# One small DMA added between ScalarE's first two weight loads

## The chip, the cores and the metric

The kernel runs on the 8 cores of one Trainium2 chip. Each core works on one element of the batch of 8, with its own copy of all inputs in DRAM; nothing passes between the cores. The time is in device microseconds, and it is the time of the slowest of the 8 cores.

## The reference

Two blocks follow each other. In the first, x is 256 tokens by 512 features for a batch element; three projections, a softmax attention over the 256 tokens, a two-layer perceptron of width 2048 with exact GELU, a one-hot row, a second perceptron over the 1024 joined features, and a clip:

```python
q, k, v = x @ Wq, x @ Wk, x @ Wv
attn = softmax(q @ k.T * V ** -0.5)
attn_out = attn @ v @ Wp + bp
cms_out = gelu(attn_out @ cW1 + cb1) @ cW2 + cb2 + target_embed
modifier = gelu(concat([attn_out, cms_out]) @ mW1 + mb1) @ mW2 + mb2
out = clip(x + cms_out + modifier, 0.0, 1.0)
```

The second block is an adapter chosen by the element's role: down to 256 features, GELU, up to 512, added to its input, and a layer normalisation with the role's gamma and beta.

## The kernel before

Tokens lie along the free dimension and features along the partitions, so x comes in as four blocks of 128 features by 256 tokens (`xT`, 128 KB each). Every product is done in pairs: a 32-bit operand is split into a high part (a copy rounded to the matrix type, made by ScalarE, line 266) and a low part (the difference, made by VectorE, line 372), and TensorE runs three matmuls for each product, high by high, high by low and low by high (lines 535 to 537).

All weights are cut into units of 128 partitions by 2048 values, 1 MB each. There are 24 units ahead of the adapter: four of the attention (Wq, Wk, Wv, Wp), eight of the first perceptron and twelve of the second. A unit goes from DRAM into one of 6 slots of `raw`, is split into one of 5 slots of `w_hi` and `w_lo`, and is then used. The first two units, Wq and Wk, lie in a DRAM tensor of their own, `front_weights`, because they are loaded in finer pieces: unit 0 in five pieces of 128, 128, 256, 256 and 256 KB, unit 1 in four pieces of 256 KB. Each piece is contiguous in DRAM and has a semaphore of its own (`unit0_in0` and so on); `load_piece` (lines 197 to 202) issues one. I number the pieces from 0.

The order of the head is written out by hand. SP's queue gets x block 0, piece 2 of unit 0, x block 1, piece 3, x block 2, piece 4, x block 3, the four pieces of unit 1, then unit 2, the bias columns and the code and role tags (128 rows of 8 bytes), and from then on one unit after the other as slots come free. ScalarE's queue gets pieces 0 and 1 of unit 0, and these two are its only DMAs. Behind them ScalarE waits for a tile of zeros, runs one small activation with its table load (line 285), and then makes the high parts in order: piece 0, piece 1, then for each further block of x the block and its weight piece, then the pieces of unit 1.

TensorE first runs 13 matmuls on zeros (line 552). The Q projection (lines 561 and 564) then goes block by block of x: for block 0 two matmuls need piece 0 and two need piece 1, then come the low parts. The K projection follows (line 535 on, by way of `projected`), then scores, V, softmax, attention and the perceptrons. GpSimd makes constants at the start and gathers the adapter's rows late.

Of the kernel before, what the change touches and what calls it, by code (L numbers as in the profile page):

```python
# [12 lines left out]
P = 128  # L13
# [8 lines left out]
FINE = 2  # L22
# [6 lines left out]
DMA = 16  # L29
# [13 lines left out]
def build_program():  # L43
    F32, F32R, I32 = mybir.dt.float32, mybir.dt.float32r, mybir.dt.int32
# [4 lines left out]
    front = nc.dram_tensor("front_weights", [FINE, P * UNIT], F32, kind="ExternalInput").ap()  # L49
# [3 lines left out]
    adapters = nc.dram_tensor("adapters", [R * P, UNIT], F32, kind="ExternalInput").ap()  # L53
    downs = nc.dram_tensor("down_bias", [R * P, KC], F32, kind="ExternalInput").ap()
    norms = nc.dram_tensor("norm_rows", [R, 3 * V], F32, kind="ExternalInput").ap()
    out = nc.dram_tensor("out", [T, V], F32, kind="ExternalOutput").ap()
    out_v = out.rearrange("(q p) v -> q p v", p=P)

# [3 lines left out]
    def sb(name, shape, dt):  # L62
        size = 4
        for n in shape[1:]:
            size *= n
        at = top[0]
        top[0] += (size + 31) // 32 * 32
        assert top[0] <= nc.sbuf_usable_end, (name, top[0])
        return nc.alloc_sbuf_tensor_at(name, shape, dt, offset=at)
# [47 lines left out]
    AH = sb("adapter_hidden_pair", [P, KC, 2, T], F32R)  # L117
    norm = sb("norm", [P, 3, V], F32)
    up = sb("b_up_pair", [P, V], F32R)

    with ExitStack() as es:  # L121
        bank = [es.enter_context(nc.psum_tensor(f"bank{i}", [P, V], F32)) for i in range(8)]

        def sem(name):
            return es.enter_context(nc.semaphore(name))
# [5 lines left out]
        fine_in = [[sem(f"unit{u}_in{j}") for j in range(len(EDGES[u]) - 1)] for u in range(FINE)]  # L131
        raw_in = [sem(f"raw_in{i}") for i in range(RAW_SLOTS)]
        cols_sem, tags_sem, down_in, norm_in = sem("cols_in"), sem("tags_in"), sem("down_in"), sem("norm_in")
        adapter_in = sem("adapter_in")
        x_hi = [sem(f"x_hi{k}") for k in range(VC)]
        x_lo, split_hi, split_lo = (sem(n) for n in ("x_lo", "split_hi", "split_lo"))
        const_made, rows_made, zeros_made, consts, row_made = sem("const_made"), sem("rows_made"), sem("zeros_made"), sem("consts"), sem("row_made")
# [55 lines left out]
        def span(u, j):  # L193

            at = slice(EDGES[u][j], EDGES[u][j + 1]) if u < FINE else slice(j * PIECE, (j + 1) * PIECE)
            return at, pieces_before(u) + j + 1

        def load_piece(queue, u, j):

            at, _ = span(u, j)  # L200
            piece = front[u, P * at.start:P * at.stop].rearrange("(p n) -> p n", p=P)
            queue.dma_start(raw[:, u, at], piece).then_inc(fine_in[u][j], DMA)
# [61 lines left out]
        def _(act):  # L264
# [15 lines left out]
                copy(w_hi[:, u % SPLIT_SLOTS, at], raw[:, u % RAW_SLOTS, at], split_hi)  # L280

            load_piece(act, 0, 0)
            load_piece(act, 0, 1)
            act.wait_ge(zeros_made, 1)
            nc.scalar.activation(woken[:, :], zeros[:, 0:1].bitcast(F32), ACT.Copy)
# [84 lines left out]
        def _(dve):  # L370
# [134 lines left out]
            def norm_gamma(q):  # L505
                dve.wait_ge(mv_done, q + 1)
                for _, at in PARTS[q]:
                    nc.vector.scalar_tensor_tensor(gam[:, q, at], bank[Y_BANK[q]][:, at], mv[:, q, 0:1], norm[:, 0, at],  # L508
                                                   ALU.subtract, ALU.mult).then_inc(yg_done, 1)
# [280 lines left out]
```

## Time and profile before

| | |
|---|---|
| median of 3 runs | 170.2 us (169.62 to 170.84) |
| the profiled execution's own time | 170.35 us |
| its span, slowest core | 168.6 us |
| spans of the 8 cores | 166.6 to 168.6 us |
| TensorE busy | 157.7 us, 94% |
| VectorE, ScalarE, GpSimd busy | 102.0, 92.8, 8.5 us |
| DMA, over the span | 28.29 MB, mean 168 GB/s |

The span runs from the first to the last instruction of a core; the own time of an execution has some 1.7 us more, which lie around the span. A busy share is an average over stages that have different limits. The span cut into 40 slices of 4.2 us shows TensorE at 9 tenths or more in all slices but the first two (6 and 3) and the last two; the rate of the DMA engines is 97 GB/s in the first slice, 231 in the second and over 300 in the next seven. The granted clock of TensorE averages 0.985 to 0.996 over the span on the eight cores.

### The profile page before, as it was taken

To read this page: it belongs to the slowest core of one execution; us is meant where nothing else is said; L and a number is where in the kernel's file an instruction comes from. 1 tells how busy PE (TensorE), PEld (TensorE's weight loads), DVE (VectorE), ACT (ScalarE), POOL (GpSimd) and SP (SyncE) were. 2 spreads that over 40 slices of the span, in tenths; PEclk is the share of its full clock that TensorE was granted. 3 is DMA by queue.
4 is the path that set the end of the run, shared out by engine and by line. 5 is a ranking of instruction groups with operands and counts; after the bars stand their busy time and mean duration, and the time that the engine had idled before them with its cause. 6 is when DMAs were issued, how large, how long until landed. Compare 5 with 4: busy or idle time off the path is not lost.

```text
span 168.6 us, 3515 instructions; the slowest of 8 cores (166.6 to 168.6 us)
## 1 busy us (share of the span) xinstructions
PE 157.7 (94%) x1247; PEld 154.7 (92%) x1247; DVE 102.0 (60%) x164; ACT 92.8 (55%) x161; POOL 8.5 (5%) x19
## 2 busy tenths in 40 slices
PE   6399999999999999999999999999999999999940
PEld 6299997899999999999999999999999999999920
DVE  2286676895699655555569296317661676168264
ACT  3275746567999475756265695416661766123300
POOL 2000000000000000000000000282000000000021
PEclk9999999999999999999999999999999999999998
DMA  7799999987469854475342947457000000000003
GB/s 97 231 312 322 343 346 332 342 305 249 161 225 326 286 202 132 167 251 185 120 198 56 346 144 268 188 235 200 4 0 0 6 0 0 0 4 0 0 2 124
DMA packets 6096, 28.29 MB, mean 168 GB/s; under 512 B 960, under 2 KB 1984, under 8 KB 3136
## 3 DMA queue, kind: packets, MB, share of 16 engines
q1 hardware_dynamic: 5472, 25.98, 45.7%
q0 software_dynamic: 320, 1.84, 3.3%
q10 hardware_dynamic: 288, 0.26, 0.8%
q8 instruction: 10, 0.16, 0.4%
q14 instruction: 6, 0.05, 0.1%
HBM read 27.55 MB, written 0.52 MB: 166 GB/s over the span
## 4 chain that ended last, share of the span: by engine, by line
PE 89%; DMA 3%; DVE 3%; issue 2%; ACT 1%; DVEq 1%; ACTq 0%
PE bank L535 27%; PE bank L536 27%; PE bank L537 27%; DMA raw<-front_weights 3%; PE bank L561 3%; PE bank L564 2%; PE bank L713 1%; DVE ln_stats L499 1%; PE bank L731 1%; DVE w_lo L372 1%; DVE y_gamma L508 1%; DVEq L121 0%; PE bank L607 0%; ACT v_pair L266 0%; PE bank L737 0%
## 5 line engine op out<-in xcount | busy, mean ns | idle before, releaser
L372 DVE TENSOR_TENSOR w_lo<-raw,w_hi 128x1024 fp32r<-128x1024 f32 (+2 forms) x55 | 60.7, 1126 | 16.6 <-ACT w_hi L266 15.3
L266 ACT ACTIVATE w_hi<-raw 128x1024 fp32r<-128x1024 f32 (+2 forms) x55 | 52.6, 982 | 5.0 <-DMA raw<-front_weights 4.0
L536 PE MATMUL bank<-attn_pair,w_hi 128*128 128x256 f32 x128 | 36.1, 282 | 0.0
L537 PE MATMUL bank<-attn_pair,w_lo 128*128 128x256 f32 x128 | 36.1, 282 | 0.0
L535 PE MATMUL bank<-attn_pair,w_hi 128*128 128x256 f32 x128 | 36.1, 282 | 0.0
L535 PE MATMUL bank<-hidden_pair,w_hi 128*128 128x256 f32 x128 | 36.0, 281 | 0.0
L536 PE MATMUL bank<-hidden_pair,w_hi 128*128 128x256 f32 x128 | 36.0, 281 | 0.0
L537 PE MATMUL bank<-hidden_pair,w_lo 128*128 128x256 f32 x128 | 35.9, 281 | 0.0
L341 ACT ACTIVATE hidden_pair<-bank,cols 128x256 fp32r<-128x256 f32 x32 | 15.4, 481 | 35.9 <-PE bank L537 35.9
L372 DVE TENSOR_TENSOR hidden_pair<-hidden,hidden_pair 128x256 fp32r<-128x256 f32 x32 | 14.0, 439 | 29.4 <-ACT hidden L342 29.4
L537 PEld LDWEIGHTS bank<-attn_pair,w_lo 128*128 128x128 f32 x128 | 24.4, 191 | 0.0
L536 PEld LDWEIGHTS bank<-attn_pair,w_hi 128*128 128x128 f32 x128 | 24.4, 191 | 0.0
L535 PEld LDWEIGHTS bank<-attn_pair,w_hi 128*128 128x128 f32 x128 | 24.4, 190 | 0.0
L537 PEld LDWEIGHTS bank<-hidden_pair,w_lo 128*128 128x128 f32 x128 | 24.2, 189 | 0.0
L536 PEld LDWEIGHTS bank<-hidden_pair,w_hi 128*128 128x128 f32 x128 | 24.2, 189 | 0.0
L535 PEld LDWEIGHTS bank<-hidden_pair,w_hi 128*128 128x128 f32 x128 | 24.1, 188 | 0.0
L536 PE MATMUL bank<-cms_pair,w_hi 128*128 128x256 f32 x72 | 20.3, 282 | 0.0
L535 PE MATMUL bank<-cms_pair,w_hi 128*128 128x256 f32 x72 | 20.3, 281 | 0.0
L537 PE MATMUL bank<-cms_pair,w_lo 128*128 128x256 f32 x72 | 20.1, 279 | 0.0
L342 ACT ACTIVATE hidden<-bank,cols 128x256 f32<-128x256 f32 x32 | 15.3, 479 | 0.0
L537 PEld LDWEIGHTS bank<-cms_pair,w_lo 128*128 128x128 f32 x72 | 13.6, 190 | 0.0
L535 PEld LDWEIGHTS bank<-cms_pair,w_hi 128*128 128x128 f32 x72 | 13.6, 189 | 0.0
(112 smaller groups left out, 191.8 us busy)
## 6 DMA issues: line engine op xcount, KB each, us to landing
raw<-weights SPq DMA_DIRECT2D x22, 1024.0 KB, 5.5
raw<-front_weights SPq DMA_DIRECT2D x7, 256.0 KB, 7.0
x<-xT SPq DMA_DIRECT2D x4, 128.0 KB, 6.0
raw<-front_weights ACTq DMA_DIRECT2D x2, 128.0 KB, 4.3
out<-result SPq DMA_DIRECT2D x1, 256.0 KB, 2.0
out<-result SPq DMA_DIRECT2D x2, 128.0 KB, 1.8
cols<-bias_cols SPq DMA_DIRECT2D x1, 22.0 KB, 10.2
tags<-code_role SPq DMA_DIRECT2D x1, 1.0 KB, 9.8
```

The costliest lines, as they stand in the source:

```text
L266: nc.scalar.activation(dst, src, ACT.Copy, **more).then_inc(done, 1)
L341: nc.scalar.activation(HP[:, s % H_SLOTS, 0, :], src, ACT.Gelu, bias=bias)
L342: nc.scalar.activation(hid[:, s % 4, :], src, ACT.Gelu, bias=bias).then_inc(act_done, 1)
L372: nc.vector.tensor_tensor(dst, src, part.bitcast(F32), ALU.subtract).then_inc(done, 1)
L499: nc.vector.bn_stats(stats[:, q, :], bank[Y_BANK[q]][:, :]).then_inc(st_done, 1)
L508: nc.vector.scalar_tensor_tensor(gam[:, q, at], bank[Y_BANK[q]][:, at], mv[:, q, 0:1], norm[:, 0, at], ALU.subtract, ALU.mult).then_inc(yg ...
L535: mm(dst, w[0], a[0], start=first, stop=False)
L536: mm(dst, w[0], a[1], start=False, stop=False)
L537: return mm(dst, w[1], a[0], start=False, stop=last)
L561: mm(tokens(Q_BANK[f]), weight(0, k * V + f * P, P)[0], pair(XP, k)[i], start=k == 0 and i == 0, stop=False)
L564: m = mm(tokens(Q_BANK[f]), weight(0, k * V + f * P, P)[1], pair(XP, k)[0], start=False, stop=k == VC - 1)
L713: mm(bank[Y_BANK[q]][:, f * P:(f + 1) * P], ZP[:, f, 1 - i, q * P:(q + 1) * P], ident_r[:, :], start=False, stop=False)
```

## The change

ScalarE issues one DMA more, between its loads of piece 0 and piece 1 of unit 0. Its source is `front_weights` seen as 128 rows of 4096 values, 64 for each of the two units, of which it takes the first 2 values of each: 8 bytes at places that lie 16 KB apart, over all of the 2 MB of the two units. Its target is a new tile `touched` of 2 values in each of 128 partitions, which nothing reads. It raises a new semaphore, `touched_in`, that nothing waits for. All else stays as it was.

```diff
+    touch = front.rearrange("u (a n) -> (u a) n", a=P // FINE)[:, 0:2]
...
     up = sb("b_up_pair", [P, V], F32R)
+    touched = sb("touched", [P, 2], F32)
...
-        adapter_in = sem("adapter_in")
+        adapter_in, touched_in = sem("adapter_in"), sem("touched_in")
...
             load_piece(act, 0, 0)
+            act.dma_start(touched[:, :], touch).then_inc(touched_in, DMA)
             load_piece(act, 0, 1)
             act.wait_ge(zeros_made, 1)
             nc.scalar.activation(woken[:, :], zeros[:, 0:1].bitcast(F32), ACT.Copy)
```

## Rows read from the trace of the kernel before

**Rows 1.** Span (first to last instruction) and mean granted clock of four cores.
```profile
core 0: 168.5 us, clock 0.996
...
core 4: 167.3 us, clock 0.985
...
core 6: 168.6 us, clock 0.996
core 7: 166.7 us, clock 0.990
```

**Rows 2.** Chain of waits, core 6, its head: start us, us, what.
```profile
1.06 0.41 ACTq L202
1.50 5.78 DMA raw<-front_weights
7.37 0.42 ACT w_hi L266
```

**Rows 3.** Timeline, core 6: start us, us, engine line op out<-in [idle before <-releaser].
```profile
1.06 0.90 ACTq L202 DMA_DIRECT2D raw<-front_weights  x2
...
1.52 0.42 SPq L202 DMA_DIRECT2D raw<-front_weights  x1
...
2.05 1.28 ACT L285 ACT_TABLE_LOAD   x1 [2.05 <-DVE zeros L380]
...
3.34 0.20 ACT L285 ACTIVATE woken<-zeros 128x1 f32<-128x1 f32 x1
...
4.04 0.42 ACT L266 ACTIVATE w_hi<-raw 128x256 fp32r<-128x256 f32 x1 [0.49 <-DMA raw<-front_weights]
...
7.37 0.42 ACT L266 ACTIVATE w_hi<-raw 128x256 fp32r<-128x256 f32 x1 [2.91 <-DMA raw<-front_weights]
...
7.93 1.62 PE L561 MATMUL bank<-x_pair,w_hi 128*128 128x256 f32 x6 [2.56 <-ACT w_hi L266]
...
16.05 0.28 PE L535 MATMUL bank<-x_pair,w_hi 128*128 128x256 f32 x1
```

**Rows 4.** Timeline, core 7, the same stretch.
```profile
5.14 0.42 ACT L266 ACTIVATE w_hi<-raw 128x256 fp32r<-128x256 f32 x1 [0.52 <-DMA raw<-front_weights]
...
5.70 1.62 PE L561 MATMUL bank<-x_pair,w_hi 128*128 128x256 f32 x6 [0.17 <-ACT w_hi L266]
...
6.65 0.42 ACT L266 ACTIVATE x_pair<-x 128x256 fp32r<-128x256 f32 x1 [1.10 <-DMA x<-xT]
...
13.08 0.28 PE L535 MATMUL bank<-x_pair,w_hi 128*128 128x256 f32 x1
```

**Rows 5.** Timeline, core 0: the copy of piece 1 and the first K matmul.
```profile
7.29 0.42 ACT L266 ACTIVATE w_hi<-raw 128x256 fp32r<-128x256 f32 x1 [2.64 <-DMA raw<-front_weights]
...
15.90 0.28 PE L535 MATMUL bank<-x_pair,w_hi 128*128 128x256 f32 x1
```

**Rows 6.** Windows, core 6: stretch, us, busy by engine, PEclk, DMA share, GB/s.
```profile
3.00:4.00 1.00, 1.00 (x7) 1.00 (x6) 0.31 (x3) 0.54 (x2) 0.00 (x0) 1.00 1.69 233
4.00:5.00 1.00, 1.00 (x6) 0.85 (x5) 0.90 (x3) 0.42 (x1) 0.00 (x0) 1.00 0.53 19
```

**Rows 7.** Windows, core 7.
```profile
3.00:4.00 1.00, 1.00 (x7) 1.00 (x6) 0.20 (x3) 0.53 (x2) 0.00 (x0) 1.00 1.08 389
4.00:5.00 1.00, 0.96 (x5) 0.70 (x5) 0.90 (x3) 0.42 (x1) 0.00 (x0) 1.00 1.28 209
5.00:6.00 1.00, 0.83 (x3) 0.57 (x4) 0.50 (x2) 0.42 (x1) 0.00 (x0) 1.00 0.92 113
```

**Rows 8.** Core 6, bias columns and tags: timeline, then issues (KB, us to landing).
```profile
7.57 0.53 SPq L219 DMA_DIRECT2D cols<-bias_cols  x1
...
8.14 0.65 SPq L220 DMA_DIRECT2D tags<-code_role  x1
...
cols<-bias_cols SPq DMA_DIRECT2D x1, 22.0 KB, 10.2
tags<-code_role SPq DMA_DIRECT2D x1, 1.0 KB, 9.8
```

## The prediction, made before the changed kernel ran

> **What bounds the kernel now.** I read four views in this order: spans by core, the chain of waits of the slowest core, the timelines of the first 16 us on several cores, and the DMA rate in short windows of the same stretch. The page of the profile comes first of all: the matrix engine is busy for 94% of the span, and its slices show 9 tenths everywhere but in the first two slices and the last two. So there is little to win between 20 and 160 us; what a DMA at the head can move is the head.
>
> The spans lie between 166.6 and 168.6 us, and the two slowest cores, 6 and 0, stand over a microsecond behind the third, core 4 [rows 1]. The chain of core 6 says where its head goes: ScalarE's issue, then one transfer of a front weight piece that takes 5.78 us from 1.50 to 7.28, then the copy at 7.37, then the matmuls [rows 2]. That transfer is the second 128 KB piece of the first unit, which I call piece 1; the change puts its new DMA just ahead of it, in the same queue. On core 6 ScalarE sat idle 2.91 us for it, and the matmuls behind it began at 7.93, which is 2.56 us of idle TensorE; the K projection began at 16.05 [rows 3]. On core 7 the same copy ran at 5.14 after 0.52 us of idle time, the matmuls at 5.70, the K projection at 13.08 [rows 4]. Core 0 looks like core 6: copy at 7.29, K at 15.90 [rows 5]. So the kernel's time, which is that of the slowest core, is set by how late piece 1 lands there.
>
> How much of a delay at the head reaches the end can be read from the two cores: K starts 2.97 us apart (16.05 less 13.08), the spans end 1.94 us apart by the listed 168.6 and 166.7, so about 0.65 of it arrives. The rest is taken up by waits that an early core meets later.
>
> Why piece 1 is late stands in the windows. On core 6 the DMA engines delivered 233 GB/s from 3 to 4 us and then 19 GB/s from 4 to 5 [rows 6]: everything in flight stood still, not one queue. Core 7 ran at 389 GB/s from 3 to 4, kept 209 from 4 to 5 and dipped to 113 from 5 to 6 [rows 7]. There the dip fell after piece 1 had landed, on the second block of x, which ScalarE copied only at 6.65 after 1.10 us of idle time [rows 4], and TensorE still had work. Both cores have the dip; they differ in what it catches.
>
> **The change part by part.** Nothing is removed. Added are one tile of 8 bytes a partition, one semaphore that nobody waits for, and one DMA of 1 KB on ScalarE's queue between pieces 0 and 1. The tile is allocated last and moves no other; I cost tile and semaphore at nothing.
>
> *The issue.* ScalarE's two issues take 0.90 us together, 0.45 each [rows 3]. The nearest row for an issue of the new shape (128 rows of 8 bytes) is that of the tags on SP, 0.65 us [rows 8]. So the issue of piece 1 and ScalarE's work behind it move by 0.45 to 0.65 us. Of that work the table load goes from 2.05 to about 2.5 and the small activation from 3.34 to about 3.8, ending at 4.0 with its 0.20 us. The first copy began at 4.04, after 0.49 us of idle time [rows 3]: the cover is just long enough at 0.45, and 0.16 us short at 0.65, which would cost that on a path that then waits for piece 1 anyway. Nothing, then.
>
> *Piece 1.* This is the term that counts. From below: the data of piece 1 wait their turn behind piece 0 in the same ring, so a later issue may be hidden and only the new packets count. The tags are such a transfer, right behind the bias columns in one ring: issued at 7.57 and 8.14, landing after 10.2 and 9.8 us, so at 17.8 and 17.9 [rows 8]. 128 rows of 8 bytes thus took at most 0.2 us of the ring. From above: the whole issue, 0.45 to 0.65 us. A second way to an upper value: SP's piece 2 has 128 rows of 2 KB and is in flight at the same time; if each of the 128 small packets lets one such row pass, piece 1 waits for 256 KB at the 389 GB/s of rows 7, which is 0.67 us. The Trainium skill, "DMA: Bandwidth & Descriptors", section on queues, rings and completion order, states just that: each DMA engine goes round the queues that have work, a packet at a time, so that small packets cost a turn each. By that rule the term is 0.67 us; no row here shows an 8-byte transfer against another queue, and the tags had none beside them. I take 0.45 us, between 0.2 and 0.67 and nearest to the issue row, since piece 1's own turn is served right after the issues.
>
> *To the end.* Times 0.65 this is 0.3 us (0.1 to 0.45). Where a stall of the kind on core 6 holds everything until a moment of its own, the delay before it is hidden and less than 0.3 remains. The work beside it, SP's pieces and x, moves 1 KB later at most: nothing; they may even gain the turn that piece 1 gives up.
>
> *Piece 1's successor.* If piece 1 became early on core 6, the next late thing would be x's second block, as on core 7.
>
> **The sum** is +0.3 us on the profiled execution, whose time is 170.35 us (span 168.6 and 1.7 around it): 170.65. The median of the runs shown is 170.2, 0.15 lower, so I forecast **170.5 us**. Own range of this case: 170.0 to 170.9, with the spread of the runs (169.62 to 170.84) in mind.
>
> **Rivals.**
>
> *The touch takes the stall away (26%).* The new reads go to 128 places 16 KB apart over the 2 MB that the front pieces are read from. If the standstill is the price of the first read of some region and not of its time, these reads pay it ahead of the big ones. For it: the dip exists on both cores, and later slices carry 300 GB/s with no such hole. Against it: SP issues piece 2 at 1.52 [rows 3], ahead of the touch at about 1.5 to 2.0, so the touch is not ahead of what stood still on core 6; x's second block, which no touched place covers, waited on core 7; and both first transfers, equally fresh, came through. Price: cores 6 and 0 fall to the level of the others, so that core 4 with 167.3 sets the time: 1.3 us less, 168.9 us; at best the level of core 7, 1.9 us less, 168.3 us.
>
> *The touch is caught itself, and piece 1 with it (20%), slower.* Piece 1 is the queue's next entry behind 128 scattered reads. If these stand still as rows 6 show for the bulk, piece 1 cannot pass them; it starts late and then meets the dip that other cores see from 5 to 6. The difference between a piece 1 that missed the dip and one that met it is 7.37 less 5.14, 2.2 us. Once more on core 6, with a 0.65 share, is 1.45 us: 171.7; with all of it arriving, because no slack is left on so late a core, 172.4. It decides from the point where piece 1 is copied later than about 9.0 us on the slowest core. For it: piece 1 is already last in the chain [rows 2]. Against: small packets are little data, and the standstill seems to be one per core.
>
> *No effect that reaches the end (6%).* The stall ends when it ends, and piece 1 lands at 7.3 as before: 170.2 us. This would also hold if the DMA were only an issue slot.
>
> The forecast itself has 48%.
>
> **Numbers.** 1% is 1.7 us, about what a measurement of this kernel can tell from no change. Faster by more needs nearly the best end of the first rival: two thirds of its 26%, as other executions may have worse heads than this one, makes 0.17. Slower by more: 0.14 of the 20%, and 0.02 for a forecast case gone to its upper ends, 0.16. Within 1%: 0.67. The range takes the first rival to its best end and the slower one to a little above the lower of its two prices: 168.4 to 171.9.
>
> **What would show it.** The two issues of ScalarE become three, about 1.35 us long, and the table load begins at 2.5. The first copy stays at 4.0 to 4.3. On a core whose piece 1 came well (copy at 5.14) the copy comes at 5.3 to 5.8: this is the step of 0.45. If it comes at 5.2, the small packets and the issue were hidden; if past 6.5, the touch held it. On the slow cores the copy stays at 7.3 to 7.9; if all eight copy before 6.3, the touch took the stall away. The window from 4 to 6 us tells the same: a rate that no longer falls under 150 GB/s on any core speaks for the first rival. Between 20 us and the end nothing should move. What would make the forecast wrong above all is that I take the standstill as untouched by 1 KB of reads, and its cause is not in the rows.

## The result and the profile after

The changed kernel takes 171.04 us (median of 20 runs), the kernel before 170.2 us (20 runs). The ratio is 1.0054 with a 95% interval of 1.004 to 1.0068: 0.8 to 0.9 us slower, clear of the noise and under 1%. The ratio is over the fast executions; one in twenty of each kernel was slow, at about 188 us. The forecast was 170.5 us with a range of 168.4 to 171.9, which holds the result; but the loss is nearly three times the 0.3 us of the sum. The profiled execution took 171.49 us against 170.35.

Spans and granted clock of the changed kernel's cores, which answer to [rows 1]:

```profile
core 1: 169.8 us, clock 0.966
...
core 4: 166.5 us, clock 0.994
core 5: 169.0 us, clock 0.994
core 6: 169.3 us, clock 0.967
core 7: 167.6 us, clock 0.984
```

The shortest span is as before (166.5 us, before 166.6); the long ones are longer, and four lie past 168.6 us, the longest before. The chain of waits of the slowest core, core 1, the longest pieces of its head (start us, us, what), answers to [rows 2]:

```profile
1.99 6.88 DMA raw<-front_weights
...
9.51 1.62 PE bank L564 x6
```

The same transfer leads the chain, issued at 1.99 in place of 1.50 and 6.88 us under way in place of 5.78. Core 1's timeline (start us, us, engine line op, idle before) against [rows 3]:

```profile
1.06 0.41 ACTq L204 DMA_DIRECT2D raw<-front_weights  x1
1.51 0.45 ACTq L285 DMA_DIRECT2D touched<-front_weights  x1
...
1.99 0.45 ACTq L204 DMA_DIRECT2D raw<-front_weights  x1
...
2.53 1.28 ACT L288 ACT_TABLE_LOAD   x1 [2.53 <-issue]
...
3.98 0.42 ACT L268 ACTIVATE w_hi<-raw 128x256 fp32r<-128x256 f32 x1
...
8.95 0.42 ACT L268 ACTIVATE w_hi<-raw 128x256 fp32r<-128x256 f32 x1 [4.54 <-DMA raw<-front_weights]
...
9.51 1.62 PE L564 MATMUL bank<-x_pair,w_hi 128*128 128x256 f32 x6 [4.38 <-ACT w_hi L268]
```

The three issues, the table load at 2.53 and a first copy at 3.98 are as forecast. Then ScalarE stands idle 4.54 us for piece 1. Core 7, which in [rows 4] copied piece 1 at 5.14 after 0.52 us, now reads:

```profile
4.52 0.42 ACT L268 ACTIVATE w_hi<-raw 128x256 fp32r<-128x256 f32 x1 [0.50 <-DMA raw<-front_weights]
...
7.59 0.42 ACT L268 ACTIVATE w_hi<-raw 128x256 fp32r<-128x256 f32 x1 [2.66 <-DMA raw<-front_weights]
```

What is in the two queues at that time shows in the DMA view of core 7 from 3.6 to 4.1 us (packets, MB, share of 16 engines; q1 is SP's, q10 ScalarE's), first before, then after:

```profile
q1 hardware_dynamic: 66, 0.13, 65.1%
q10 hardware_dynamic: 69, 0.07, 39.2%
```

```profile
q1 hardware_dynamic: 90, 0.16, 83.7%
q10 hardware_dynamic: 77, 0.02, 16.1%
```

Before, ScalarE's queue moves 0.07 MB of piece 1 in this half microsecond; after, much the same number of packets carries 0.02 MB. Of these 77 packets 54 are 8-byte ones, and the 0.02 MB are the last rows of piece 0; piece 1 has not begun. The windows of core 1 show the standstill that follows (stretch, us, busy by engine, PEclk, DMA share, GB/s), as in [rows 6]:

```profile
3.00:4.00 1.00, 1.00 (x7) 1.00 (x6) 0.39 (x3) 0.99 (x3) 0.00 (x0) 1.00 1.07 320
4.00:5.00 1.00, 1.00 (x6) 0.84 (x5) 0.86 (x3) 0.40 (x2) 0.00 (x0) 1.00 0.78 111
5.00:6.00 1.00, 0.13 (x2) 0.00 (x0) 0.00 (x0) 0.00 (x0) 0.00 (x0) 1.00 0.81 158
...
8.00:9.00 1.00, 0.00 (x0) 0.00 (x0) 0.00 (x0) 0.06 (x1) 0.00 (x0) 0.60 1.05 299
9.00:10.00 1.00, 0.49 (x2) 0.53 (x3) 0.54 (x2) 1.00 (x3) 0.00 (x0) 0.50 1.10 306
...
14.00:15.00 1.00, 1.00 (x7) 1.00 (x7) 1.00 (x2) 0.98 (x2) 0.00 (x0) 0.50 0.94 306
15.00:16.00 1.00, 1.00 (x10) 1.00 (x10) 0.84 (x3) 0.63 (x1) 0.00 (x0) 0.99 0.98 296
```

The rate falls from 320 to 111 and 158 GB/s; on the same core before the change it fell from 386 to 194 and 160. Over the eight cores the mean from 4 to 5 and from 5 to 6 us is 159 and 139 GB/s, before 188 and 173. The touch removed nothing of the standstill.

The start of piece 1's copy on all eight cores (us), from their timelines, is the number that the rest turns on:

| core | 0 | 1 | 2 | 3 | 4 | 5 | 6 | 7 | mean |
|---|---|---|---|---|---|---|---|---|---|
| before | 7.29 | 6.22 | 7.16 | 5.14 | 7.22 | 5.23 | 7.37 | 5.14 | 6.35 |
| changed | 6.79 | 8.95 | 7.16 | 7.78 | 6.31 | 8.75 | 8.35 | 7.59 | 7.71 |

Before, cores 3, 5 and 7 copied piece 1 by 5.3 us, ahead of the lowest rates; now no core does before 6.3. Which cores these are changes from one execution to the next. A late copy does not always come with a deep fall in the rate: before, cores 2 and 4 copied at 7.16 and 7.22 while their rate stayed at 219 GB/s or more from 4 to 7 us; there the data of piece 1 began only at 4.19 and 4.58 us. The mean is 1.36 us later, the mean start of the first K matmul 1.23 us later (14.55 to 15.78), the mean span 0.72 us longer (167.40 to 168.12).

### The profile page after: what moved, and what is told of

Its sections match the earlier page's. It is cut to its first block, busy times and chain, and to the rows that moved or that the text cites. A ratio compares the mean times of both kernels' runs of the same rounds, so it can differ in the third digit from the quotient of the medians.

```text
span 169.8 us, 3516 instructions; the slowest of 8 cores (166.5 to 169.8 us)
## 1 busy us (share of the span) xinstructions
PE 157.2 (93%) x1247; PEld 154.5 (91%) x1247; DVE 101.9 (60%) x164; ACT 92.7 (55%) x161; POOL 8.6 (5%) x19
## 4 chain that ended last, share of the span: by engine, by line
PE 90%; DMA 4%; DVE 2%; issue 2%; ACTq 1%; DVEq 1%; ACT 0%
PE bank L538 28%; PE bank L539 27%; PE bank L540 27%; DMA raw<-front_weights 4%; PE bank L564 3%; PE bank L567 2%; PE bank L716 1%; DVE ln_stats L502 1%; PE bank L734 1%; DVE y_gamma L511 1%; DVEq L123 0%; PE bank L740 0%; PE bank L711 0%; ACTq L285 0%; PE bank L610 0%
```

## The experiments

Three things come with the added DMA: it reads scattered fresh places, it has 128 packets, and it stands ahead of piece 1, which is issued 0.48 us later and is third in its queue. The theories give the loss (or a hidden gain) to one of them. Each kernel ran in turns with the kernel before on the same chip; where nothing else is said a ratio comes from five rounds of such turns. Means over the eight cores are of one profiled execution each: they scatter more than the ratios do.

| kernel | ratio to before, 95% | mean copy of piece 1 | mean first K matmul |
|---|---|---|---|
| before | 1 | 6.35 | 14.55 |
| changed | 1.0054 (1.004 to 1.0068) | 7.71 | 15.78 |
| one near KB | 1.0065 (1.0048 to 1.0083) | 7.99 | 16.06 |
| wait, no DMA | 0.9989 (0.9975 to 1.0003) | 6.37 | 14.90 |
| behind piece 1 | 1.0007 (0.999 to 1.0024) | 6.45 | 15.44 |
| ahead of piece 0 | 1.0039 (1.0023 to 1.0055) | 8.22 | 16.35 |
| 64 rows | 1.0066 (1.0047 to 1.0085) | 8.70 | 16.95 |
| 16 rows, 3 rounds | 1.0041 (1.0016 to 1.0065) | 7.70 | 15.82 |
| on SP's queue | 0.9988 (0.9964 to 1.0013) | 5.09 | 14.62 |
| x block 1 first | 0.9936 (0.9911 to 0.996) | 5.67 | 14.77 |
| x block 1 first, and the DMA | 1.005 (1.0027 to 1.0074) | 8.48 | 16.56 |
| pieces 0 and 1 joined | 0.9933 (0.9907 to 0.9959) | 4.76 (joined) | 13.72 |
| joined, x block 1 first | 0.9937 (0.9909 to 0.9965) | 4.98 (joined) | 13.71 |

### Does it matter what is read?

```diff
-    touch = front.rearrange("u (a n) -> (u a) n", a=P // FINE)[:, 0:2]
+    touch = front[0, 0:P * 2].rearrange("(p n) -> p n", p=P)
```

> The extra DMA keeps its 128 packets of 8 bytes, its place and its issue, but reads one contiguous KB at the start of piece 0 in place of 128 places over 2 MB. Theory A (place in the queue and later issue push piece 1 into the standstill; what is read does not matter): as the changed kernel, ratio 1.003 to 1.008, mean start of piece 1's copy over the cores 7.3 to 8.1 us (before 6.35, changed 7.7). Theory B (the scattered reads to fresh places stand still themselves and hold piece 1): back to 0.998 to 1.002, mean copy 6.3 to 6.8 us. Theory C (scattered reads do warm something, and the loss hides a gain): slower than the changed kernel, ratio above 1.008.

Measured 1.0065, mean copy 7.99 us: as slow as the changed kernel, within the two intervals. Reading one KB that piece 0 reads anyway costs what reading 128 fresh places costs, so the scattered reads do not hold the queue, and no gain that they might hide shows. Theory B falls, and so does C as it was stated (above 1.008).

### The later issue alone

```diff
             load_piece(act, 0, 0)
+            act.wait_ge(zeros_made, 1)
             load_piece(act, 0, 1)
```

> The kernel before, with ScalarE waiting for the tile of zeros between the issues of pieces 0 and 1 instead of issuing a DMA: piece 1 is issued about 0.5 us later (2.0 in place of 1.5), nothing else is added. Theory A in its issue form (the later issue alone does it): ratio 1.003 to 1.008, mean copy of piece 1 at 7.3 to 8.1 us. Theory A in its queue form (the 128 packets' turns do it) or theory B: ratio 0.998 to 1.002, mean copy 6.3 to 6.9 us.

This run did not do what it was meant to. The zeros are there at 1.46 us (VectorE's memset, 1.19 and 0.27 us long), before ScalarE's first issue is over, so piece 1 was issued 0.06 us later and not 0.5. Its 0.9989 and 6.37 us are those of the kernel before run once more, and say nothing on the later issue. They do show how far single profiles differ: the mean first K matmul is 14.90 here and 14.55 there.

### The DMA behind piece 1, and ahead of piece 0

```diff
             load_piece(act, 0, 0)
-            act.dma_start(touched[:, :], touch).then_inc(touched_in, DMA)
             load_piece(act, 0, 1)
+            act.dma_start(touched[:, :], touch).then_inc(touched_in, DMA)
```

> The same scattered DMA, issued behind piece 1 instead of ahead of it (a wait for its semaphore is added at the very end, where it has long landed). Theories A and B: piece 1 is as before, ratio 0.998 to 1.002, mean copy 6.3 to 6.6 us. Theory C (reading the places helps once it does not push piece 1): faster, ratio 0.990 to 0.997, and the blocks of x and the pieces after it land earlier.

1.0007 and 6.45 us: where it does not stand ahead of piece 1 the DMA costs nothing that can be measured. This kernel has the added tile and semaphore too, so these cost nothing that can be measured either. Its mean first K matmul of 15.44 us is late all the same; it is of one execution that took 170.86 us, above this kernel's median of 170.63, and the ratio decides here. The DMA gains nothing either. The standstill is there whole, on core 6 of this kernel:

```profile
3.00:4.00 1.00, 1.00 (x7) 1.00 (x6) 0.19 (x2) 0.99 (x2) 0.00 (x0) 1.00 2.38 236
4.00:5.00 1.00, 0.92 (x6) 0.66 (x5) 0.82 (x3) 0.45 (x2) 0.00 (x0) 1.00 0.12 2
```

Issued first of all:

```diff
+            act.dma_start(touched[:, :], touch).then_inc(touched_in, DMA)
             load_piece(act, 0, 0)
-            act.dma_start(touched[:, :], touch).then_inc(touched_in, DMA)
             load_piece(act, 0, 1)
```

> The same scattered DMA, issued ahead of piece 0, so it is the first entry of ScalarE's queue. Pieces 0 and 1 are both issued 0.45 us later. Theory A: piece 0 lands 0.2 to 0.5 us later and piece 1 is as late as in the changed kernel, ratio 1.003 to 1.010. Theory B: the DMA's own landing takes over 3 us from its issue and piece 0 with it, ratio above 1.008. Theory C (it warms the places): the standstill between 4 and 6 us is gone on all cores, mean copy of piece 1 below 5.8 us, ratio below 0.997.

1.0039, and a surprise in size: piece 0's copy starts at 6.26 us in the mean (before 4.51), since now its tail is caught too, and piece 1's at 8.22. The DMA itself had landed at 3.78 in the mean, 2.7 us after its issue, so theory B fails here as well. All 128 places had been read by then, ahead of pieces 1, 3 and 4 and of unit 1, and the standstill came all the same: the mean rates from 4 to 5 and from 5 to 6 us were 113 and 116 GB/s, before 188 and 173. That is the end of the warming rival for the places that it named; x and the later weights were read ahead in no run.

### How many packets?

```diff
-            act.dma_start(touched[:, :], touch).then_inc(touched_in, DMA)
+            act.dma_start(touched[0:64, :], touch[0:64, :]).then_inc(touched_in, DMA)
```

> The changed kernel's DMA cut to 64 rows of 8 bytes (half the packets; a wait for its semaphore at the very end). Turns theory (each small packet in ScalarE's ring lets one 2 KB packet of piece 2 pass, and the lost time puts piece 1 into the standstill): piece 1's data begin 0.4 us later than before instead of 0.8; mean copy of piece 1 6.7 to 7.3 us (before 6.35, changed 7.7), ratio 1.001 to 1.004. Threshold rival (any DMA between the two loads costs the whole, whatever its size): mean copy 7.5 to 8.0 us, ratio 1.004 to 1.008.

1.0066 and 8.70 us: not less than with 128 rows, and the copy later than either theory had it. The test is muddied: this form takes longer to issue (0.53 us, and 0.58 for piece 1 behind it on core 7, with piece 1 issued at 2.09), and its small packets began 0.35 us later than those of the changed kernel. A cleaner dose is one packet per DMA engine, the same line with `[0:16, :]`:

> The changed kernel's DMA cut to 16 rows of 8 bytes, issued at the same place by ScalarE. Turns theory: one small packet per DMA engine costs one turn, some 0.1 us; mean copy 6.3 to 6.8 us, ratio 0.998 to 1.003. Rival (after the run with 64 rows, which cost as much as 128): any second transfer between the pieces costs the whole, by its own descriptor work or its completion; mean copy 7.5 us or more, ratio 1.004 to 1.008.

1.0041 and 7.70 us. An eighth of the packets moves the mean copy as far as all of them, and the intervals do not tell the two ratios apart; the turns theory said 6.3 to 6.8. Its profile shows why. ScalarE's issues and the copy of piece 1 on core 6:

```profile
1.06 0.41 ACTq L204 DMA_DIRECT2D raw<-front_weights  x1
1.50 0.45 ACTq L286 DMA_DIRECT2D touched<-front_weights  x1
1.99 0.44 ACTq L204 DMA_DIRECT2D raw<-front_weights  x1
...
7.59 0.42 ACT L269 ACTIVATE w_hi<-raw 128x256 fp32r<-128x256 f32 x1 [2.63 <-DMA raw<-front_weights]
```

and its queues from 4.05 to 4.5 us, then from 4.5 to 5.0:

```profile
q1 hardware_dynamic: 26, 0.03, 32.7%
q10 hardware_dynamic: 1, 0.00, 0.1%
```

```profile
q1 hardware_dynamic: 90, 0.10, 98.2%
q10 hardware_dynamic: 47, 0.05, 45.3%
```

The small packets are through, piece 1's issue ended at 2.43, and still ScalarE's queue has one packet in 0.45 us; piece 1 comes only after 4.5. SP's queue has no more than a third of the engines' time in these 0.45 us, so it does not take all the turns; I read this as piece 1 not being in the queue yet. Over the eight cores the first packet of piece 1 starts at 3.75 us in the mean before the change, 4.39 with 128 small packets and 4.47 with 16, and with the DMA ahead of it on this queue it starts before 4.1 on no core as long as SP's order is the old one. (On five of the eight cores with 16 packets piece 0 itself was late, its last packet starting at 3.99 to 4.36; on the other three, core 6 among them, it was not, and piece 1 still began at 4.21 to 4.55.)

### The same DMA on SP's queue

```diff
                 sp.dma_start(x[:, k, :], xT[k]).then_inc(x_in[k], DMA)
+                if k == 0:
+                    sp.dma_start(touched[:, :], touch).then_inc(touched_in, DMA)
```

> The same DMA of 128 scattered rows of 8 bytes, issued by SP between x block 0 and piece 2 instead of by ScalarE between pieces 0 and 1 (a wait for its semaphore at the very end); every SP issue behind it comes 0.45 us later. If the loss is the place ahead of piece 1 in its own ring: piece 1 keeps its landing or gains, since the small packets take turns with it instead of 2 KB rows; mean copy of piece 1 5.2 to 6.3 us, piece 2 lands later than in the kernel before, ratio 0.995 to 1.003. If 128 small packets anywhere in the first traffic slow or hold all of it: mean copy 7 us or more, ratio 1.004 to 1.010.

0.9988, with piece 1 copied at 5.09 us in the mean, on no core later than 5.64. The 128 packets start between 3.14 and 3.87 us in the mean, in the changed kernel between 3.57 and 4.43, now in the other queue, and piece 1 gains 1.26 us by the mean; piece 2 pays (it lands at 7.26, before 6.08), and the time stays. Piece 2, now third in SP's queue, issued at 1.97 and behind the same 128 packets, starts its data at 3.65 in the mean (3.48 to 3.76); piece 1, third in ScalarE's queue in the changed kernel and issued at 1.98, starts at 4.39. Core 6 has a deep standstill, from 4 to 5 us, and does not mind it. Its window, then ScalarE's first copies on its timeline:

```profile
4.00:5.00 1.00, 0.94 (x5) 0.67 (x4) 0.84 (x3) 0.78 (x2) 0.00 (x0) 1.00 0.06 23
```

```profile
4.22 0.79 ACT L271 ACTIVATE w_hi<-raw 128x256 fp32r<-128x256 f32 x2 [0.68 <-DMA raw<-front_weights]
```

Both copies, pieces 0 and 1, ran at 4.22 to 5.0: piece 1 had landed when the rate fell to 23 GB/s.

### Piece 1 beside smaller rows, without and with the DMA

```diff
-            for k in range(VC):
-                sp.dma_start(x[:, k, :], xT[k]).then_inc(x_in[k], DMA)
-                if k + 2 < len(fine_in[0]):
-                    load_piece(sp, 0, k + 2)
+            for k in range(2):
+                sp.dma_start(x[:, k, :], xT[k]).then_inc(x_in[k], DMA)
+            load_piece(sp, 0, 2)
+            load_piece(sp, 0, 3)
+            sp.dma_start(x[:, 2, :], xT[2]).then_inc(x_in[2], DMA)
+            load_piece(sp, 0, 4)
+            sp.dma_start(x[:, 3, :], xT[3]).then_inc(x_in[3], DMA)
```

> The kernel before with SP's order changed: x block 1 (rows of 1 KB) ahead of piece 2 (rows of 2 KB); no extra DMA. Turns theory: piece 1 shares its turns with 1 KB rows, so it ends about 0.3 us earlier (8 turns by some 40 ns) and meets the standstill on fewer cores: mean copy 5.4 to 6.1 us, ratio 0.994 to 0.999. Rival (the standstill does not care what is in flight, and the order only trades piece 1 against piece 2): mean copy 6.2 to 6.5 us, ratio 0.998 to 1.003.

0.9936, faster than the kernel before, mean copy 5.67 us (range of the cores 4.81 to 6.47). With rows of half the size beside it, piece 1's first packet starts at 3.66 us in the mean (before 3.75) and its last at 4.77 (before 5.76), ahead of most of the standstill. Now the added DMA on top of that order:

> The kernel of the run e6_x1_first with the extra DMA of 128 rows of 8 bytes put back between pieces 0 and 1. Turns theory: the small packets now alternate with 1 KB rows, so piece 1's data begin about 0.45 us later than without it (8 turns of 46 + 9 ns), not 0.75 as beside piece 2; ratio to the kernel before 0.999 to 1.004, 0.003 to 0.006 above that of e6_x1_first. Latency rival (the 8-byte reads are slow in themselves): the data begin 0.8 us later here too, ratio 1.004 to 1.009.

1.005, which is 0.011 above the same order without it; the mean copy goes from 5.67 to 8.48. The start of piece 1's data moved by 0.54 us (3.66 to 4.20), between the two forecasts of 0.45 and 0.8. The price was about twice the 0.003 to 0.006 that the turns theory gave; the ratio itself lies inside the 1.004 to 1.009 of its rival, whose later start did not come. A copy that moves 2.8 us for half a microsecond fits a price that the standstill sets.

### Does the standstill follow the traffic?

```diff
+            sp.wait_ge(const_made, 7)
             for k in range(VC):
...
+            act.wait_ge(const_made, 7)
             load_piece(act, 0, 0)
```

> The kernel before, with SP and ScalarE waiting for GpSimd's constants, so that all loads start about 1.2 us later (first issue at about 2.3 us). No extra DMA. If the standstill belongs to the traffic (it comes so long after the first packets), it moves to about 5.2 to 6.7 us and the share of cores whose piece 1 is caught stays near 5 of 8; the time is 0.6 to 1.2 us longer. If it belongs to the time since the program's start or to something beside the loads, it stays at 4 to 5.6 us, and piece 1, now in flight at 4.7 to 5.8, is caught on all cores while the rate is high again from 5.6 on.

This kernel has one execution that can be used, of 171.89 us, and no ratio; it lies 1.3 us above the 170.56 of the kernel before beside it, a little more than the 0.6 to 1.2 expected. The loads start at 2.24 us, 1.18 later than before. Core 1's windows:

```profile
4.00:5.00 1.00, 0.71 (x4) 0.42 (x2) 0.00 (x0) 0.70 (x2) 0.00 (x0) 1.00 1.24 287
5.00:6.00 1.00, 0.02 (x1) 0.05 (x1) 0.69 (x3) 0.42 (x1) 0.00 (x0) 1.00 1.63 97
6.00:7.00 1.00, 0.45 (x2) 0.25 (x2) 0.36 (x2) 0.00 (x0) 0.00 (x0) 1.00 0.23 72
7.00:8.00 1.00, 0.00 (x0) 0.00 (x0) 0.00 (x0) 0.00 (x0) 0.00 (x0) 1.00 0.95 259
```

The standstill moved along, to 5 to 7 us, and again caught piece 1 on about half the cores (copies at 9.27, 8.72, 8.52 and 9.07 us on cores 1, 3, 5 and 7, on the others at 7.22 or earlier). Over the eight cores the mean rate is 324 GB/s from 4 to 5 us, then 199, 146 and 149. In this one execution, then, it goes with the loads and not with the time since the program's start. What makes it, none of the runs shows.

### Pieces 0 and 1 in one load

```diff
-EDGES = [[0, V // 2, V, 2 * V, 3 * V, 4 * V], [0, V, 2 * V, 3 * V, 4 * V]]
+EDGES = [[0, V, 2 * V, 3 * V, 4 * V], [0, V, 2 * V, 3 * V, 4 * V]]
...
-            load_piece(act, 0, 1)
...
-            split(0, 1)
...
-                        if i == 0 and (f == 0 or k == 0 and f == VC // 2):
-                            pe.wait_ge(split_hi, span(0, 0 if k == f == 0 else k + 1)[1])
+                        if i == 0 and f == 0:
+                            pe.wait_ge(split_hi, span(0, k)[1])
```

(SP's loop and the other splits are renumbered to suit.)

> The kernel before with pieces 0 and 1 joined: one load of 256 KB in rows of 2 KB, issued by ScalarE first, one split of 512 columns. No extra DMA. Turns theory: 8 packets per engine in the ring in place of 16, so the second half of the data comes in half the turns beside SP's rows; both halves land at about 4.4 us, ahead of the standstill on most cores, the third to sixth matmul start at 5.0 to 5.8 us (mean before about 7), and only the first two start later, by 0.3 to 0.5 us. Ratio 0.990 to 0.997. Rival (the standstill catches the bytes in flight whatever their packets): ratio 0.998 to 1.004.

0.9933: 168.97 us (median). One transfer, the first in its queue, lands in the mean at 4.7 us with all 256 KB, when piece 0 alone landed at 4.4 before. The spans are the even ones that a head without a late piece gives:

```profile
core 0: 167.0 us, clock 0.994
core 1: 166.4 us, clock 0.993
core 2: 167.5 us, clock 0.995
...
core 6: 166.5 us, clock 0.995
```

The gain is not only that the data are earlier. The standstill is later too, with the first issue at the same 1.05 us: the mean rate is 312 GB/s from 4 to 5 us and 118 from 5 to 6 (before 188 and 173). Why it moves, no run shows.

With x block 1 ahead of piece 2 as well:

> The joined piece of the run e11_one_piece and x block 1 ahead of piece 2 as in e6_x1_first. If the two gains come from one cause (piece 1 ahead of the standstill), they do not add: ratio 0.989 to 0.995, at most 0.002 below the better of the two. If they are separate they add: 0.985 to 0.989.

0.9937, no better than the joined piece alone, and the mean first K matmul is the same (13.71 and 13.72). The two gains do not add, as one common cause would have it: the data of piece 1 are in ahead of the standstill. Either version beats both kernels.

## Why the prediction was right, and where it was not

**What bounds the kernel** held: the slowest core's chain still begins with piece 1, and long spans go with a late copy of it (8.95, 8.35, 8.75 on cores 1, 6 and 5 with 169.8, 169.3 and 169.0 us; 6.31 on core 4 with 166.5).

**The issue** held: three issues up to 2.44 us, table load at 2.53, and the first copy at 4.28 in the mean, before 4.51. It was covered. Piece 1 was issued 0.48 us later.

**Piece 1** is the term that was mis-sized. The prediction took 0.45 us; the mean copy moved 1.36 us. Two things lie in this. First, the start of its data moved by 0.64 us, near the upper bound of 0.67. The bound's mechanism, turns, would have been enough: while the 128 small packets of the changed kernel went out, 115 to 162 of the other queue's did, by core. But it was not needed: with 16 packets in place of 128 the start is at 4.47, where turns alone would have left it some 0.1 us later than 3.75. The rule of the Trainium skill, "DMA: Bandwidth & Descriptors", section "Queues, rings and completion order", is that each DMA engine goes round the queues packet by packet. The near equal counts of the two queues agree with it (66 and 69 on core 7 before, 90 and 77 after), but it does not set the price here. That an 8-byte row costs a whole turn was the prediction's own step: the page's packet holds several descriptors. Second, the prediction reasoned that a standstill hides a small delay of what waits behind it. At best that holds for a piece that is already caught. On cores 3, 5 and 7 piece 1 had been ahead, with its last packet starting at about 4.5 us where the rate begins to fall; now it was behind, and the copy moved by 2.64, 3.52 and 2.45 us. That is 8.6 of the 10.9 us that the eight copies moved together. The forecast had this step at 5.3 to 5.8 us for a core whose piece 1 came well; none of these three was under 7.5. A delay next to such an edge costs the edge, not the delay. Core by core this compares one execution with one other, and the five remaining cores moved between 0.9 us earlier and 2.7 us later.

**To the end**, 0.65 was about right: 0.72 us of mean span for 1.23 us of K start is 0.59.

**The sum** of +0.3 us became +0.84 in the medians. The direction was right; the case's own range of 170.0 to 170.9 us was missed by 0.14. The full range holds the result because it had been widened for the rivals, and that is no merit of the 0.45 us.

**The rivals.** The touch that takes the stall away fell, for the reason given against it and more: even ahead of everything it left the standstill. The slower rival was half right. Piece 1 did meet the standstill, but its cause, that the small scattered reads stand still, is wrong: the near KB does the same. Its price of 1.45 us was too high. It was the 2.2 us between an early and a caught copy, put on core 6, which was caught already; most of the loss fell on early cores, which had first to become the slowest. The slowest core after the change is one that had been in between, core 1 (6.22 to 8.95), and core 6 itself moved from 7.37 to 8.35. Core 1's 8.95 us lies just short of the 9.0 that the rival named.

**What stays open.** The runs separate the place ahead of piece 1 in ScalarE's queue from what is read, from the number of packets and from the traffic as such. They do not separate the 0.48 us of later issue from being third in the queue, since the run meant for that did not delay the issue. One row speaks for the place: with the DMA first of all, piece 0, issued at 1.50 as second, starts its data at 3.22 in the mean, 1.7 us behind its issue; by that lag a piece 1 issued at 1.98 would start at 3.7, when its queue falls free anyway, and it starts at 4.4. Two rows speak against a rule of the place alone: the third transfer of SP's queue, behind the same 128 packets and issued at 1.97, starts at 3.65 in the mean, and with x block 1 ahead of piece 2 ScalarE's third starts as early as 3.76 on core 1. So what SP's queue holds seems to have a part in it. None of this is shown.

## What to carry to other kernels

Read where the rate of the first loads falls and which transfer ends just ahead of it on the good cores. A DMA put in front of that one in its queue moved its copy by 1.36 us in the mean here, with 128 packets of 8 bytes and with 16 alike; the same DMA in the other queue or behind it cost nothing that could be measured. Better still, make the first needed data one transfer: joining the two 128 KB pieces gave 0.67%, which agrees with the advice of the Trainium skill, "DMA: Bandwidth & Descriptors", section "Rules for kernel authors", to coalesce small transfers. A kernel whose time is that of the slowest of eight cores must be judged by all eight: the mean span moved by 0.72 us, the longest by 1.2 (168.6 to 169.8).

## What the runs showed that was not expected

Most cores have a standstill of the loads, down to 2 GB/s over a whole microsecond (core 6 with the DMA behind piece 1). It is not equally deep on all: in the kernel before, six of the eight fall to 161 GB/s or less from 4 to 5 or from 5 to 6 us, and two do not. It begins some 3 us behind the first issue, and 4 us with pieces 0 and 1 joined; it moves with the start of the loads and does not go away when the places were read before. Packets under way take long in it: on core 6 before, 16 packets that started between 3.68 and 4.22 us took over a microsecond each, up to 1.86, where the usual 2 KB packet takes 0.084, and from 4.22 to 5.17 no packet started in either queue. The third transfer in ScalarE's queue starts its data at 4.4 us in the mean though its issue ended at 2.4 and, on core 6 with 16 small packets ahead, the queue stood nearly empty. A DMA of 64 rows took 0.53 us to issue and made the next one take 0.58, where 128 rows and 16 rows took 0.45. And core 1 of the changed kernel, in a stretch of 4.38 us without a matmul, shows the granted clock at 0.60 from 8 to 9 us and at 0.50, the lower of its two levels, from 9 to 15. The windows from 10 to 15 us count 6 or 7 matmuls each, those from 15 on, at 0.99 to 1.00, 10 or 11. What the clock costs there cannot be read off this, since core 6 before also counts only 6 or 7 in each window from 9 to 14 us, at a granted clock of 1.00.
